# Gated cross-attention and a mixture of experts: paired weighted sums, another opening, residual tokens added in the sums' bank

## The diff under test

The loop runs over turns 1 to 7; what stood in turns -2 to 0 is written out as an opening of its own, and a table gives each use its pair of banks in place of the fixed rotation. In the loop the weighted sums of two duos are issued one behind the other, between the high scores and the turned maxima. The first context row is split on VectorE, and the first x row normalised there. The gate's tanh scales the values when they leave PSUM. For the last 128 tokens TensorE puts the residual tokens into a bank and adds the turned sums to it; VectorE reads its statistics from that bank and ScalarE copies it out. The router's product of the first tokens stands behind the loop. Each expert's weights have a buffer of their own, and are loaded one after the other. In the last batch row, heads 0 and 1, and 2 and 3, share a bank and a reciprocal.

```diff
-BUSY = {"start": 15, "products": 3, "keys": 4, "weights": 4, "values": 2, "tokens": 4}
+BUSY = {"start": 18, "products": 3, "keys": 4, "weights": 0, "values": 0, "tokens": 1}
 G_BUFS = LAG + 1
+SPLIT_IN = {1: [0], 2: [1], 3: [2], 4: [3], 5: [4, 5], 6: [6], 7: []}
+AT_ONCE = 1
...
-TURNS = range(-2, HALVES + 1)
+TURNS = range(1, HALVES)
+LAST_GROUPS = [(0, 1), (2, 3), (4,), (5,), (6,), (7,)]
+LAST_BANKS = NG * LAST + len(LAST_GROUPS) - 2
...
 def uses_in(n):
 
-    uses = [("P", 2 * n), ("S", 2 * (n + 1) + 1), ("G", n + 2), ("P", 2 * n + 1)]
-    uses += {HALVES - 3: [("Y", 0)], HALVES - 2: [("X", 0)], HALVES - 1: [("R", 0)]}.get(n, [])
-    uses += [("V", (n + 1) // 2)] if n % 2 else []
-    uses += [("S", 2 * (n + 2)), ("M", n + 1)]
-    many = {"P": DUOS, "S": 2 * HALVES, "G": HALVES, "V": B, "M": HALVES, "Y": 1, "X": 1, "R": 1}
-    return [(use, i) for use, i in uses if 0 <= i < many[use]]
-
-
-RING = [use for n in TURNS for use in uses_in(n)]
+    scores, maxima, keys = -n % RING_PAIRS, (1 - n) % RING_PAIRS, (2 - n) % RING_PAIRS
+    other = [("V", (n + 1) // 2, keys)] if n % 2 else [("Y", 0, keys)] if n == HALVES - 2 else []
+    if n == 1:
+        uses = [("S", 2 * n + 3, maxima), ("G", n + 2, keys), ("P", 2 * n + 1, scores), *other, ("S", 2 * n + 4, maxima), ("M", n + 1, scores)]
+    elif n == HALVES - 1:
+        uses = [("P", 2 * n, scores), ("X", 0, maxima), ("P", 2 * n + 1, scores)]
+    else:
+        uses = [("P", 2 * n, scores), ("G", n + 2, keys), ("S", 2 * n + 3, maxima), ("M", n + 1, maxima if n == HALVES - 2 else scores if other else keys)]
+        uses += [*other, ("S", 2 * n + 4, maxima), ("P", 2 * n + 1, scores)]
+    many = {"P": DUOS, "S": 2 * HALVES, "G": HALVES, "V": B, "M": HALVES, "Y": 1, "X": 1}
+    return [((use, i), pair) for use, i, pair in uses if i < many[use] and (use, i) not in HEAD]
+
+
+HEAD = {("G", 0): 0, ("S", 0): 1, ("S", 1): 2, ("G", 1): 0, ("M", 0): 2, ("P", 0): 1, ("V", 0): 2, ("S", 2): 0, ("P", 1): 1,
+        ("S", 3): 2, ("G", 2): 0, ("M", 1): 1, ("S", 4): 1, ("P", 2): 2}
+PAIRS_USED = [*HEAD.items()] + [use for n in TURNS for use in uses_in(n)]
+RING, PAIR_OF = [[used[k] for used in PAIRS_USED] for k in range(2)]
 RING_AT = {use: n for n, use in enumerate(RING)}
-RING_PAIRS = 3
+EARLIER = [max((m for m in range(n) if PAIR_OF[m] == PAIR_OF[n]), default=None) for n in range(len(RING))]
...
-            def load_weights(e):
-
-                need(sp, wl_done, e - len(w_raw) + 1)
-                sp.dma_start(w_raw[e % len(w_raw)][:, :], w_all[e, :, :]).then_inc(w_in[e % len(w_raw)], 16)
-
             for i in range(2):
                 sp.dma_start(wqk_s[:, 2 * i:2 * i + 2, :], wqk[:, 2 * i:2 * i + 2, :]).then_inc(wqk_in[i], 16)
-            sp.wait_ge(xc0_in, 16)
+            sp.wait_ge(c0_in, 16)
+            sp.dma_start(kst[:, :], small).then_inc(small_in, 16)
             sp.dma_start(wvo_s[:, :, :], wvo).then_inc(wvo_in, 16)
             sp.dma_start(xc_s[:, 1, :, :], xc[:, 1, :, :]).then_inc(xc1_in, 16)
             sp.dma_start(xc_s[:, 2:B, :, :], xc[:, 2:B, :, :]).then_inc(xc_in, 16)
-            for e in range(len(w_raw)):
-                load_weights(e)
-            sp.dma_start(xr[:, :, :], xres).then_inc(xr_in, 16)
-            for e in range(len(w_raw), EXPERTS):
-                load_weights(e)
+            sp.wait_ge(xc_in, 16)
+            for e in range(EXPERTS):
+                if e == 2:
+                    sp.dma_start(xr[:, :, :], xres).then_inc(xr_in, 16)
+                if e >= AT_ONCE:
+                    sp.wait_ge(w_in[e - AT_ONCE], 16)
+                sp.dma_start(w_raw[e][:, :], w_all[e, :, :]).then_inc(w_in[e], 16)
...
-            def duo_scores(banks, d):
+            def duo_products(banks, d):
...
+            def duo_scores(banks, d):
+
+                m, p = divmod(d, 2)
+                if d not in (0, 2):
+                    duo_products(banks, d)
                 pe.wait_ge(mi_done, m + 1)
...
             def turn_sums(banks, t):
 
-                pe.wait_ge(acc_done[0], t + 1)
-                pe.wait_ge(*((norm_done, NG * LAST + HEADS) if t == PAIRS - 1 else (acc_done[1], t + 1)))
+                for p in range(2):
+                    pe.wait_ge(acc_done[p], t + 1)
                 for ib in range(JB):
                     mm = pe.transpose(sums_of(t)[:, P * ib:P * ib + P], acc[t][:, ib, :, :].rearrange("p b c -> p (b c)"), kst[:, K_ID:K_ID + P])
+                return mm
+
+            def residual_tokens(t):
+
+                pe.wait_ge(xr_done, 1)
+                pe.wait_ge(norm_done, normed(LAST_BANKS - 2))
+                pe.matmul(sums_of(t), kst[:, K_ID:K_ID + P], xr[:, t, :], start=True, stop=False)
+
+            def add_sums(t):
+
+                pe.wait_ge(acc_done[0], t + 1)
+                pe.wait_ge(norm_done, NG * LAST + HEADS)
+                for ib in range(JB):
+                    mm = pe.matmul(sums_of(t)[:, P * ib:P * ib + P], acc[t][:, ib, :, :].rearrange("p b c -> p (b c)"), kst[:, K_ID:K_ID + P],
+                                   start=False, stop=(ib == JB - 1))
...
+            ring("G", 0)
+            ring("S", 0)
+            ring("S", 1)
+            ring("G", 1)
+            value_projections()
+            pe.wait_ge(max_done, 1)
+            duo_products(ring_of("P", 0), 0)
+            ring("M", 0)
+            ring("P", 0)
+            ring("V", 0)
+            ring("S", 2)
+            ring("P", 1)
+            ring("S", 3)
+            ring("G", 2)
+            weighted(0)
+            ring("M", 1)
+            pe.wait_ge(max_done, 4)
+            duo_products(ring_of("P", 2), 2)
+            ring("S", 4)
+            ring("P", 2)
             for n in TURNS:
-                ring("P", 2 * n)
-                ring("S", 2 * (n + 1) + 1)
+                if n > 1:
+                    ring("P", 2 * n)
+                if n == 1:
+                    ring("S", 2 * n + 3)
+                    weighted(1)
+                    ring("G", n + 2)
+                    ring("P", 2 * n + 1)
+                    ring("V", 1)
+                    ring("S", 2 * n + 4)
+                    weighted(2)
+                    ring("M", n + 1)
+                    continue
                 ring("G", n + 2)
+                ring("S", 2 * n + 3)
                 weighted(2 * n - 1)
-                ring("P", 2 * n + 1)
-                if n == HALVES - 3:
-                    ring("Y", 0)
-                if n == HALVES - 2:
-                    ring("X", 0)
-                if n == HALVES - 1:
-                    ring("R", 0)
+                if n < HALVES - 1:
+                    weighted(2 * n)
+                ring("M", n + 1)
                 if n % 2:
                     ring("V", (n + 1) // 2)
-                ring("S", 2 * (n + 2))
-                if n == -2:
-                    value_projections()
-                weighted(2 * n)
-                ring("M", n + 1)
+                if n == HALVES - 2:
+                    ring("Y", 0)
+                if n == HALVES - 1:
+                    ring("X", 0)
+                ring("S", 2 * n + 4)
+                ring("P", 2 * n + 1)
+            weighted(DUOS - 2)
+            weighted(DUOS - 1)
+            residual_tokens(PAIRS - 1)
             hidden_by_tokens(0, 0)
-            turn_sums(None, PAIRS - 1).then_inc(ring_filled, 1)
-            for e in range(1, EARLY):
+            add_sums(PAIRS - 1).then_inc(ring_filled, 1)
+            for e in range(1, EARLY - 1):
                 hidden_by_tokens(e, 0)
+            route(0)
             keep_busy(BUSY["tokens"], pa_banks)
             turn_tokens(None, PAIRS - 1).then_inc(ring_filled, 1)
+            hidden_by_tokens(EARLY - 1, 0)
...
+                act.wait_ge(tanh_done, 1)
+                act.activation(u[b % 2][:, :, :, 0:C], ring_of("V", b).rearrange("p b (h c) -> p b h c", c=C), ACT.Copy, scale=tg[:, 0:1]).then_inc(u_done, 1)
...
-            act.dma_start(xc_s[:, 0, :, :], xc[:, 0, :, :]).then_inc(xc0_in, 16)
-            act.dma_start(kst[:, :], small).then_inc(small_in, 16)
+            act.dma_start(xc_s[:, 0, 0, :], xc[:, 0, 0, :]).then_inc(x0_in, 16)
+            act.dma_start(xc_s[:, 0, 1, :], xc[:, 0, 1, :]).then_inc(c0_in, 16)
             key_weights_high(0)
             context_high(0)
             key_weights_high(1)
+            keys_high(0)
+            act.wait_ge(small_in, 16)
+            act.activation(sel[:, :, :], kst[:, K_SEL:K_SEL + 2].unsqueeze(2).broadcast_to([P, 2, P]), ACT.Copy).then_inc(sel_done, 1)
+            act.activation(tg[:, :], kst[:, K_GATE:K_GATE + 2], ACT.Tanh).then_inc(tanh_done, 1)
+            keys_high(1)
+            value_weights_high()
+            max_in(0)
+            context_high(1)
+            expo(0)
+            values_out(0)
+            expo(1)
+            keys_high(2)
+            max_in(1)
             for n in TURNS:
                 expo(2 * n)
                 keys_high(n + 2)
-                if n == -2:
```

(181 more changed lines are left out.)

87 lines of the change are left out of this document (44 added, 43 removed).

## What the kernel has to compute

```python
def xattn(x, context, Wq, Wkv, Wout, bout):          # x and context: (32, 64, 256), 8 heads of 64
    q = einsum('oc,bcn->bon', Wq, x)
    k, v = split(einsum('oc,bcm->bom', Wkv, context), 2, axis=1)
    sim = einsum('bhdi,bhdj->bhij', q, k)            # 256 x 256 for each head
    out = einsum('bhij,bhdj->bhid', softmax(sim), v)
    out = transpose(out, (0, 1, 3, 2)).reshape(b, HIDDEN, -1)
    return einsum('oc,bcn->bon', Wout, out) + bout[None, :, None]

def ffn(x, gate_w, w1, w2, w3, ws1, ws2, ws3):       # 8 experts of 128 and a shared one, the best 2 count
    scores = softmax(xf @ gate_w.T)
    weights, idx = top_k(scores, 2)
    g = silu(einsum('td,eid->eti', xf, w1)) * einsum('td,eid->eti', xf, w3)
    y = einsum('etd,te->td', einsum('eti,edi->etd', g, w2), comb)
    return y + silu(xf @ ws1.T) * (xf @ ws3.T) @ ws2.T

x = x + tanh(g_xattn[0]) * xattn(layernorm(x), ctx_2048, ...)
x = x + tanh(g_ffn[0]) * ffn(layernorm(x), ...)
```

## The kernel as it stood

| | |
|---|---|
| time, median of 3 runs | 90.95 us (89.89 to 91.43) |
| time of the profiled execution | 91.59 us |
| span of its slowest core (core 6) | 89.6 us; the cores' spans are 86.4 to 89.6 us |
| TensorE matmul busy | 81.7 us (91%) |
| TensorE weight load busy | 67.3 us (75%) |
| VectorE busy | 63.2 us (71%) |
| ScalarE busy | 49.4 us (55%) |
| GpSimd busy | 45.5 us (51%) |

### Its profile

The page is one execution under the profiler, slowest core; times in us unless marked ns, Lnnn a source line. Parts: engine busy times, 40 slices in busy tenths (PEclk is TensorE's granted clock), DMA queues, the critical chain, the costliest instruction groups (busy, mean ns, idle before and its releaser), DMA issues.

```text
span 89.6 us, 2797 instructions; the slowest of 8 cores (86.4 to 89.6 us)
## 1 busy us (share of the span) xinstructions
PE 81.7 (91%) x1138; PEld 67.3 (75%) x1138; DVE 63.2 (71%) x153; ACT 49.4 (55%) x88; POOL 45.5 (51%) x62
## 2 busy tenths in 40 slices
PE   6837999979999999999999999999899999999940
PEld 3325483759878888799887888889769899999930
DVE  2004479699869976699858994757635998676990
ACT  2303436793977768779677676647023635638520
POOL 3006920630966989059890379905930003475760
PEclk9999999999999999999999999999999999999996
DMA  0763999800006032500244000600000000000003
GB/s 0 145 131 26 166 166 414 349 3 0 7 0 176 7 75 104 158 25 0 39 144 160 27 0 4 183 0 0 7 0 0 0 0 0 0 0 7 0 0 117
DMA packets 2748, 5.92 MB, mean 66 GB/s; under 512 B 304, under 2 KB 944, under 8 KB 2736
## 3 DMA queue, kind: packets, MB, share of 16 engines
q1 hardware_dynamic: 2448, 5.38, 21.0%
q10 hardware_dynamic: 288, 0.37, 2.3%
HBM read 5.48 MB, written 0.26 MB: 64 GB/s over the span
## 4 chain that ended last, share of the span: by engine, by line
PE 73%; DVE 8%; DMA 7%; issue 4%; ACT 3%; POOL 2%; SPq 0%; ACTq 0%; DVEq 0%
PE pa_banks L509 18%; PE ring_banks L478 13%; DMA wqk_s<-in_wqk 7%; PE ring_banks L451 5%; PE ring_banks L485 4%; PE ring_banks L435 4%; PE ring_banks L423 3%; PE ring_banks L373 2%; PE ring_banks L569 2%; PE ring_banks L546 2%; PE ring_banks L572 2%; PE ring_banks L570 2%; DVE x L968 2%; DVE acc L853 2%; PE ring_banks L547 2%
## 5 line engine op out<-in xcount | busy, mean ns | idle before, releaser
L825 DVE TENSOR_REDUCE nmax<-ring_banks 128x4 fp32r<-128x1024 f32 x16 | 19.5, 1218 | 4.7 <-PE ring_banks L451 4.7
L678 ACT ACTIVATE ex<-ring_banks 128x1024 f32<-128x1024 f32 x16 | 16.4, 1026 | 9.6 <-PE ring_banks L485 9.5
L1061 POOL TENSOR_TENSOR w_lo<-w_raw,w_hi 128x768 fp32r<-128x768 f32 x9 | 16.5, 1839 | 3.2 <-ACT w_hi L690 3.2
L509 PEld LDWEIGHTS pa_banks<-u,ex 128*64 128x64 f32 x480 | 15.2, 138 | 3.4 <-issue 2.7
L509 PE MATMUL pa_banks<-u,ex 128*64 128x65 f32 x480 | 17.3, 225 | 0.0
L1131 POOL TENSOR_TENSOR x<-x,ys 128x256 f32<-128x256 f32 x8 | 5.9, 740 | 9.9 <-ACT ys L756 9.5
L1051 POOL TENSOR_TENSOR cl<-xc_s,ch 128x256 fp32r<-128x256 f32 x4 | 2.9, 737 | 15.4 <-ACT ch L643 15.4
L478 PE MATMUL ring_banks<-xh,kh 64*128 64x256 f32 x64 | 7.9, 326 | 0.3 <-ACT ex L678 0.3
L451 PE MATMUL ring_banks<-kh,xh 64*128 64x512 f32 x32 | 7.5, 465 | 0.4 <-DVE nmax L825 0.3
L690 ACT ACTIVATE w_hi<-w_raw 128x768 fp32r<-128x768 f32 x9 | 7.5, 844 | 0.0
L373 PE MATMUL ring_banks<-zeros 128*1 128x256 f32 x28 | 6.2, 382 | 1.0 <-POOL zeros L1035 0.9
(11 more groups left out here) (135 smaller groups left out, 198.6 us busy)
## 6 DMA issues: line engine op xcount, KB each, us to landing
w_raw<-in_w_all SPq DMA_DIRECT2D x9, 384.0 KB, 3.4
xc_s<-in_xc SPq DMA_DIRECT2D x1, 512.0 KB, 7.5
xc_s<-in_xc ACTq DMA_DIRECT2D x1, 256.0 KB, 5.9
wqk_s<-in_wqk SPq DMA_DIRECT2D x2, 128.0 KB, 5.6
wvo_s<-in_wvo SPq DMA_DIRECT2D x1, 256.0 KB, 4.2
xc_s<-in_xc SPq DMA_DIRECT2D x1, 256.0 KB, 6.7
xr<-in_xres SPq DMA_DIRECT2D x1, 256.0 KB, 8.5
out<-x SPq DMA_DIRECT2D x2, 128.0 KB, 1.8
```

Source lines behind the costliest of these rows:

```text
L509: mm = pe.matmul(units[q:q + C, JB * heads.index(h) + ib, :], ex[d % 4][:, g, jb, P * ib + q:P * ib + q + C], u[b % 2][:, jb, h, :], start ...
L678: act.activation(ex[d % 4][:, :, :, :].rearrange("j g b i -> j g (b i)"), ring_of("P", d), ACT.Exp).then_inc(exp_done, 1)
L825: dve.tensor_reduce(columns, ring_of("S", s).rearrange("i g (p j) -> i g p j", j=N), AX.X, ALU.max, negate=True).then_inc(max_done, 1)
L1061: pool.tensor_tensor(w_lo[e][:, :], w_raw[e % len(w_raw)][:, :], w_hi[e][:, :].bitcast(F32), ALU.subtract).then_inc(wl_done, 1)
```

## A guess before measuring

The prediction took the opening as bound by a chain through VectorE and the loop by gapless TensorE work. It summed 90.95 - 2.0 - 0.5 - 0.4 = 88.05 us, stated as 88.1 us, range 86.6 to 89.8 us.

## On the chip

Change in run time: +1.6%.

The changed kernel takes 94.24 us (median of 5 runs, 92.19 to 94.80) against 90.95 us (5 runs, 89.89 to 91.43). Three of its five runs, the profiled one among them, were disturbed by a low clock on several cores; the others took 92.19 and 92.39 us, and by them the ratio is 1.0158, with a 95% interval of 1.0086 to 1.023. The forecast of 88.1 us (86.6 to 89.8) missed in size and in direction.

The account below looks back on a forecast made before the run.

Parts of the forecast that it names:

- Issuing both scores together, 2.0 us off the first weighted sum: Opening: second maxima follow the first at about 12.5 us, so the first weighted sum starts near 18, 2.0 us earlier.
- Nothing counted for the stretch of the loop, as its products stay: From 19.70 to 48.30 us: TensorE already runs without a gap, so pairing weighted sums was counted as no gain.
- 0.5 us off by the router product of the first tokens: End of the attention part: four matmuls (0.61 us) leave the gapless stretch for where TensorE waits anyway, 0.5 us off.
- 0.4 us off by the residual step: Behind the last sums: 0.48 us leaves VectorE's chain, the added residual product costs about 0.1 us, so 0.4 us off.
- The experts' part unchanged: The experts' part, behind the attention part: no change in time was forecast.
- The stated way to the other side: Loop: VectorE work has only about 2.2 us to finish in; 0.4 us waits in seven turns return 2.8 us, giving 90.9.

## Review

### Why the prediction was wrong

**The cause of the slowdown.** The change moved one instruction that the forecast did not look at: GpSimd's split of the last expert's weights went from ahead of the last tokens' inverse deviation to behind it. There it runs at the same time as VectorE's two steps that normalise those tokens, and these take 2.00 us instead of 0.60. TensorE, which waits for them, stands idle for 1.6 us, and on part of the cores its clock then falls to half for 3 to 4 us, which costs those cores another 1.2 to 1.4 us; the slowest core sets the time. Moved alone in the kernel before, that instruction raised the time from 91.5 to 94.65 us (ratio 1.040, 1.032 to 1.047). Held back in the changed kernel until the tokens were normalised, it gave 90.5 us (four runs, 88.9 to 92.4) beside a kernel before of 91.5, and the cores at full clock (mean granted clock 0.99 or more) came down from 87.9 to 86.7 us. With the gap filled by matmuls and the meeting left in place, the fallen clocks behind it were gone and the ratio to before came down from 1.016 to 1.004.

The Trainium skill, page "SBUF — State Buffer", section "Who interferes with whom", says that a VectorE `tensor_scalar` in a mode that uses both its ports and a GpSimd instruction exclude each other for the whole instruction, and whichever starts first holds the shared ports. The trace agrees, as far as it goes, for it does not name the mode: the split started 0.14 us ahead, and TensorE's first product of the normalised tokens started 0.13 us behind its end (62.15 + 1.80 = 63.95, against 64.08 us).

This explains the ratio of 1.016, which rests on the runs of 92.19 and 92.39 us. The other three runs, 94.2 to 94.8 us, had a core with a deeper loss of clock (mean 0.945 to 0.957). In the profiled one of them that core kept its clock in the tail and lost it in the opening, from 12 to 19 us, behind a wait of 2.2 us for the value weights. Such cores were not made rarer by filling the gap (5 of 40, then 7 of 64).

**Issuing both scores together, 2.0 us off the first weighted sum: right.** On core 5, 2.0 us came of the order, and 1.7 us more of a first row that was normalised sooner, which was not counted.

**Nothing counted for the stretch of the loop, as its products stay: wrong, and this is the step that lost half of the opening's gain.** A turn of the loop is half a batch row, and a duo is two of its heads; each duo has one weighted sum. The lead of core 5 over its own time before, read at the starts of the weighted sums and of the last normalising steps:

| start of | before, us | after, us | lead, us |
|---|---|---|---|
| duo 0 | 18.30 | 14.60 | 3.7 |
| duo 1 | 21.23 | 17.46 | 3.8 |
| duo 2 | 24.38 | 21.71 | 2.7 |
| duo 3 | 27.31 | 24.65 | 2.7 |
| duo 5 | 32.70 | 31.16 | 1.5 |
| duo 11 | 50.59 | 48.16 | 2.4 |
| duo 14 | 58.29 | 56.48 | 1.8 |
| last normalising steps | 64.16 | 62.29 | 1.9 |
| TensorE's product of them | 64.56 | 64.08 | 0.5 |
| end of the span | 87.7 | 87.6 | 0.1 |

Between duos 1 and 2 the lead falls by 1.1 us. Half of that is no loss, as the key products (0.5 us) now stand behind duo 1 and stood ahead of it before. The other half is a wait of 0.5 us: the values take the pair of banks that the keys of the same turn have just filled, and these first pass through ScalarE (19.21 to 19.81 us) and VectorE (19.84 to 20.53 us), which was itself idle for 0.4 us ahead of that. Between duos 3 and 5, 1.1 us go in turn 2: TensorE waits 0.8 us where the normalised row meets the first expert's split (1.12 us, not 0.41), and 0.2 us for a maximum. The 0.9 us won between duos 5 and 11 are in part the turned sums of the first tokens (0.4 us), which moved behind duo 11. Behind it, TensorE waits 0.6 us where the first tokens' normalising meets another split (2.02 us against 1.29). With GpSimd held back at the three places the cores at full clock needed 85.6 us, 2.3 us under the changed kernel and 1.9 us under the kernel before, although one split then met another normalising step (1.93 us, not 0.6) and TensorE waited 0.7 us for what stood behind it.

**0.5 us off by the router product of the first tokens: it left the stretch as forecast.** It took 0.54 us there (57.75 to 58.29 us) and now stands where TensorE waits anyway.

**0.4 us off by the residual step: mis-sized, it was 0.1.** The 0.48 us left VectorE's chain. But from the last division of VectorE to the normalising steps all eight cores need 2.62 or 2.63 us, and needed 2.68 or 2.69 us before. The product of the residual tokens, put at about 0.1 us, takes 0.35 us of TensorE (58.74 to 59.09 us), and the turned sums start 0.32 us behind the last division and not 0.15, and take 0.61 us and not 0.41.

**The experts' part unchanged: wrong.** From the last normalising steps to the end, core 5 needs 25.3 us against 23.5. With the last split held back it needs 23.9: the meeting took 1.4 us. The other 0.4 us may go with the fourth expert's product, which moved from ahead of the turned tokens to behind them; this was not tested. The clock was not unchanged either. The forecast had no term for the removed filling matmuls (1 instead of 4 ahead of the last turned tokens) nor for the clock; the longer wait left a gap behind which the clock was lost.

**The stated way to the other side was a different one.** It had VectorE too busy in each of seven turns, 0.4 us each. No trace shows that; the losses stand at four single places, three of them a meeting of VectorE and GpSimd, and the largest is behind the loop.

What stays open is why a part of the cores lose their clock in the opening. Of the 56 cores in the seven profiles seven do, one of them in the kernel before, for 3 to 7 us. TensorE's longest wait ahead of it is 1.0 to 2.2 us, for the query and key weights, the value weights, the maxima or the low part of x; but four other cores wait 1.5 to 2.0 us there and keep their clock. Since one such core is enough, medians came down less than cores: with GpSimd held back at the three places the kernel took 90.6 us in the median and 88.3 us at best, and with the value weights first besides, 89.9 us, ratio 0.978 (0.967 to 0.989).

### What to carry to other kernels

When a diff reorders work on GpSimd, look up what VectorE does at the new time: an instruction that is off the chain for its own result can still hold up one that is on it. Put long GpSimd work behind a wait for the VectorE step that it would meet, where there is slack for it, and then look where the work behind it has moved to: here that made a new meeting of 1.93 us. On several cores, read the clock of every core and not only the slowest one's rows: a wait that costs 1.4 us everywhere can cost twice that on the core that counts, and the slowest core of the one profiled run was slow for another reason.

### What the runs showed of the hardware

- Two `tensor_scalar` steps of 128x128 on VectorE: 0.60 us alone, 1.29 us beside GpSimd's adding of heads (1.04 us) in the kernel before, 2.00 to 2.07 us behind a GpSimd subtraction of 128x768 (1.80 us) that began 0.07 to 0.14 us sooner. One step of 128x256: 0.41 us alone, 1.93 us behind such a subtraction that began 0.12 us sooner. GpSimd's own time hardly changed (1.80 to 1.89 us).
- A gap of 1.4 to 1.6 us on TensorE, in a kernel that is otherwise busy nearly all the time, was followed by half the clock on some cores (3 of 8 in the profile of after, 5 of 8 with the split moved alone) and by none on the others. With filling matmuls in it none of eight lost it. In the opening, waits of 1.0 to 2.2 us were followed by half the clock on seven cores, and waits of 1.5 to 2.0 us by none on four others.
